# Start, path and attention turns of a four-layer cross-attention kernel rearranged

**Profile.** How to read it: one execution, slowest core, us unless ns; L and a number is a source line. 1 busy time by engine, 2 the same in 40 slices (tenths; PEclk the granted TensorE clock), 3 DMA queues, 4 the chain that set the end, 5 groups by cost and what they waited for, 6 DMA issues and landing times. The chain is left out here.

```text
span 995.2 us, 28553 instructions
## 1 busy us (share of the span) xinstructions
PE 838.3 (84%) x11485; PEld 630.4 (63%) x11485; DVE 728.3 (73%) x1701; ACT 572.3 (58%) x1319; POOL 439.8 (44%) x289
## 2 busy tenths in 40 slices
PE   2676997798469996789878999999999998968888
PEld 1556455686347676344556878878787876834567
DVE  4798776788745544788786859586776859889974
ACT  3471534567335553577686484756748483347774
POOL 3111212985057774487205353333526254529710
PEclk9697999999779997999978999999999999999999
DMA  7330000300511123000100101000000100000001
GB/s 221 87 125 1 1 1 25 153 2 2 213 52 53 53 51 107 1 1 2 51 4 2 29 3 28 3 29 4 29 23 8 29 3 3 3 1 1 2 2 43
DMA packets 26990, 36.16 MB, mean 36 GB/s; under 512 B 7563, under 2 KB 20300, under 8 KB 26094
## 3 DMA queue, kind: packets, MB, share of 16 engines
q1 hardware_dynamic: 21166, 27.92, 8.9%
q0 software_dynamic: 2496, 5.12, 1.9%
q10 hardware_dynamic: 3200, 1.31, 0.5%
HBM read 27.06 MB, written 7.27 MB: 35 GB/s over the span
## 5 line engine op out<-in xcount | busy, mean ns | idle before, releaser
L2178 DVE TENSOR_TENSOR soft_outs<-soft_expert_ps,soft_bias 128x512 f32<-128x512 f32 x128 | 87.3, 689 | 77.1 <-PE soft_expert_ps L1896 75.3
L1896 PE MATMUL soft_expert_ps<-soft_W,soft_slots 128*32 128x128 f32 x4096 | 126.3, 276 | 2.4 <-DVE soft_outs L2178 2.4
L1896 PEld LDWEIGHTS soft_expert_ps<-soft_W,soft_slots 128*32 128x32 f32 x4096 | 109.7, 111 | 21.5 <-issue 21.3
L1002 POOL TENSOR_TENSOR l_prob<-l_prob,l_inv 128x1024 f32<-128x1024 f32 x48 | 91.3, 1902 | 39.8 <-DVE l_inv L1156 39.4
L1988 ACT ACTIVATE soft_slots<-soft_slot_ps 128x512 f32<-128x512 f32 x128 | 69.4, 598 | 65.1 <-PE soft_slot_ps L1882 65.1
L2073 POOL TENSOR_TENSOR l_ring<-l_ring,soft_inv 128x1024 f32<-128x1024 f32 x15 | 35.1, 2370 | 103.5 <-DVE soft_inv L2171 54.6
L1141 DVE TENSOR_REDUCE l_under<-l_score 128x16 f32<-128x1024 f32 x48 | 58.6, 1222 | 27.1 <-PE l_score L1222 13.2
L1843 PE MATMUL soft_slot_ps<-phi,xnT 128*128 128x256 f32 x256 | 69.5, 409 | 7.8 <-ACT soft_spread L1976 4.7
L1105 ACT ACTIVATE l_probT<-l_turned 128x512 f32<-128x512 f32 x96 | 52.2, 594 | 33.8 <-PE l_turned L1031 33.8
L1031 PE MATMUL l_turned<-ident,l_prob 128*128 128x128 f32 x384 | 53.5, 283 | 21.0 <-POOL l_prob L1002 21.0
L1910 PE MATMUL soft_mix_ps<-soft_outs,soft_combT 128*32 128x128 f32 x2048 | 67.8, 273 | 2.1 <-DVE soft_acc L2194 2.1
(11 more groups left out here) (462 smaller groups left out, 2155.6 us busy)
## 6 DMA issues: line engine op xcount, KB each, us to landing
moe_w<-in_moe_W SPq DMA_DIRECT2D x2, 2048.0 KB, 10.0
soft_W<-in_soft_W SPq DMA_DIRECT2D x16, 256.0 KB, 2.8
kept<-early SPq DMA_DIRECT2D x1, 2048.0 KB, 6.3
l_keys<-in_moe_b SPq DMA_DIRECT2D x1, 2048.0 KB, 8.5
l_asked<-kept SPq DMA_DIRECT2D x1, 2048.0 KB, 13.3
ctxT<-in_ctxT SPq DMA_DIRECT2D x1, 1024.0 KB, 5.5
moe_rows<-xn_tok SPq DMA_DIRECT2D x4, 256.0 KB, 3.6
expert_rings<-moe_back SPq DMA_DIRECT2D x4, 256.0 KB, 5.5
```

The source lines that it names most:

```text
L1002: nc.gpsimd.tensor_tensor(prob[t % 4][:], prob[t % 4][:], inv[t % 2][:].unsqueeze(2).broadcast_to(S16), ALU.mult).then_inc(share_done, 1)
L1896: last = nc.tensor.matmul(expert_ps[c][32 * j:32 * j + 32, h, tt, :], slots[u % 3][:, h, tt, 128 * c + 32 * j:128 * c + 32 * j + 32], W[i ...
L2178: nc.vector.tensor_tensor(outs[u % 3][:, c].rearrange("p h t d -> p (h t) d"), expert_ps[c][:].rearrange("p h t d -> p (h t) d"), bias[i % ...
```

**Old kernel.**

- median of three runs: 997.29 us (996.39 to 999.38)
- the profiled execution's own time: 997.57 us
- its span in the profile: 995.2 us
- granted TensorE clock, mean: 0.952 of full speed
- TensorE busy: 838.3 us (84%)
- VectorE busy: 728.3 us (73%)
- ScalarE busy: 572.3 us (58%)
- GpSimd busy: 439.8 us (44%)
- 22.2 to 29.0 us (distances): TensorE busy: 6.31 us
- 173 to 241 us (rounds of the first attention): TensorE, VectorE, GpSimd busy: 59.12, 57.11, 54.94 us

**Task.**

```python
def _align_one(small, large):
    D = _pairwise_euclidean(small, large)
    R = _dtw_cost(D)                                   # 64 x 64 table of least costs
    i_idx, j_idx, valid = _backtrack(R, T_small, T_large)
    contrib = small[i_idx] * valid[:, None].astype(small.dtype)
    return jnp.zeros((T_large, d), dtype=small.dtype).at[j_idx].add(contrib)
# layer 0: x += align(context, layernorm(x));  x += bit_linear ffn(layernorm(x))
# layers 1, 2, 3: x += attention(layernorm(x), context);  x += expert ffn(layernorm(x))
```

**Change tried.** It has five parts.

1. `x` is loaded in four transfers, each with its own semaphore, and the constants in one; the statistics of a quarter begin when its transfer is in. The weights of the three attentions are issued at the start of `warp` instead. The squares of the context go from GpSimd in `first_norm` to ScalarE in `warp`. SyncE waits at the end of `first_norm` for `x` and the transposed context.
2. The path: instead of two comparisons and a product per half (VectorE), a middle and a squared reach are made from the two ends; VectorE subtracts the middle, ScalarE squares, VectorE compares. Columns are stored doubled, which turns one three-operand bf16 step into a subtraction.
3. `x` is added in the PSUM banks by four matmuls with the identity, ahead of the context rows; ScalarE copies the sum back.
4. In `warp` only the first four tiles get statistics; the other twelve are measured in `bit_ffn`.
5. In all three attentions a tile is turned a round later (i-3 for i-2). In the first one, from tile 4 on, the keys are spread by a copy of 32 partitions instead of a product over 128.

```diff
 def first_norm
             for dst, src, sem in core.first_loads:
                 sp.dma_start(dst, src).then_inc(sem, 16)
+            for g in range(G):
+                sp.wait_ge(core.loaded[f"x{g}"], 16)
+            sp.wait_ge(core.loaded["ctxT"], 16)
...
-            dve.wait_ge(core.loaded["x"], 16)
             for g in range(G):
+                dve.wait_ge(core.loaded[f"x{g}"], 16)
                 for t in range(4 * g, 4 * g + 4):
                     norm.statistics(t)
...
-            pool.wait_ge(core.loaded["ctxT"], 16)
-            for q in range(4):
-                own = slice(512 * q, 512 * q + 512)
-                nc.gpsimd.tensor_tensor(core.ctx_square[:, own], core.ctxT[:, own], core.ctxT[:, own], ALU.mult)
 def warp
         def _(sp):
+            for dst, src, sem in core.beside:
+                sp.dma_start(dst, src).then_inc(sem, 16)
             sp.wait_ge(cost_done, 2)
...
                 half = slice(1024 * k, 1024 * k + 1024)
+                nc.scalar.activation(core.ctx_square[:, half], ctxT[:, half], ACT.Square).then_inc(xsq_done, 1)
                 nc.scalar.activation(xsq[:, half], xnT[:, half], ACT.Square).then_inc(xsq_done, 1)
...
+            for g in range(G):
+                act.wait_ge(moved_done, g + 1)
+                if g == 0:
+                    act.wait_ge(measured, 1)
+                nc.scalar.activation(core.x[:, 4 * g:4 * g + 4, :], moved[g][:], ACT.Copy)
...
+            for g in range(G):
+                nc.tensor.matmul(moved[g][:].rearrange("p k d -> p (k d)"), core.ident,
+                                 core.x[:, 4 * g:4 * g + 4, :].rearrange("p t d -> p (t d)"), start=True, stop=False)
...
-            keep_busy(nc, core, dist_ps[0][:].rearrange("p b s -> p (b s)")[:, 0:128], 36)
+            keep_busy(nc, core, dist_ps[0][:].rearrange("p b s -> p (b s)")[:, 0:128], 10)
...
-            nc.vector.scalar_tensor_tensor(slant16, slant16, -0.5, columns, ALU.mult, ALU.add).then_inc(column_done, 1)
+            nc.vector.tensor_tensor(slant16, columns, slant16, ALU.subtract).then_inc(column_done, 1)
...
+            nc.vector.tensor_tensor(middle[:], entries[:], exits[:], ALU.add).then_inc(framed, 1)
+            nc.vector.scalar_tensor_tensor(reach[:], entries[:], 0.5, exits[:], ALU.add, ALU.subtract).then_inc(framed, 1)
+            dve.wait_ge(framed, 2)
+            nc.vector.tensor_tensor(reach[:], reach[:], reach[:], ALU.mult).then_inc(framed, 1)
...
-            for g in range(G):
-                dve.wait_ge(moved_done, g + 1)
-                xs = core.x[:, 4 * g:4 * g + 4, :]
-                nc.vector.tensor_tensor(xs, moved[g][:], xs, ALU.add).then_inc(added, 1)
...
+            dve.wait_ge(moved_done, 1)
+            for t in range(4):
+                last = nc.vector.bn_stats(stats[:, t, :], moved[0][:, t, :])
 def bit_ffn
-            nc.scalar.activation(std[:], meanvar[:, :, 1], ACT.Sqrt, bias=core.eps[:, 0:1]).then_inc(std_done, 1)
+            nc.scalar.activation(std[:, 0:4], meanvar[:, 0:4, 1], ACT.Sqrt, bias=core.eps[:, 0:1]).then_inc(std_done, 1)
             normalise(0)
+            act.wait_ge(var_done, 1)
+            nc.scalar.activation(std[:, 4:T], meanvar[:, 4:T, 1], ACT.Sqrt, bias=core.eps[:, 0:1]).then_inc(std_done, 1)
             take_in(0)
...
+            survey(4, 6)
+            deviate(0, slice(0, 4))
             normalise(0)
+            survey(6, 8)
             quantise(0)
             for t in range(4):
                 settle(t)
+            survey(8, T)
+            dve.wait_ge(stats_done, T - 4)
+            for t in range(4, T):
+                last = nc.vector.bn_aggr(meanvar[:, t, :], stats[:, t, :])
+            last.then_inc(var_done, 1)
+            deviate(1, slice(4, T))
             normalise(1)
 def attend
-                if there(i - 2):
-                    turn(i - 2, 0, turned_a, probT_a)
-                    turn(i - 2, 1, turned_b, probT_b)
+                if there(i - 3):
+                    turn(i - 3, 0, turned_a, probT_a)
+                    turn(i - 3, 1, turned_b, probT_b)
...
-                if there(i - 2):
-                    take_turned(i - 2, 0, turned_a, probT_a)
-                    take_turned(i - 2, 1, turned_b, probT_b)
+                if there(i - 3):
+                    take_turned(i - 3, 0, turned_a, probT_a)
+                    take_turned(i - 3, 1, turned_b, probT_b)
 def spread_sets
+    if t >= 4:
+        own = slice(32 * (t % 4), 32 * (t % 4) + 32)
+        return nc.gpsimd.tensor_copy(out[own], core.l1_keys[own, t // 4].rearrange("p j h d q -> p (j h d q)"))
 def build
-        load("x", core.x[:], a["x"].rearrange("(t h) s d -> (h s) t d", h=2))
-        load("consts", core.ident[:], a["ident"])
...
+        for g in range(G):
+            load(f"x{g}", core.x[:, 4 * g:4 * g + 4, :], by_token[:, 4 * g:4 * g + 4, :])
+            if g == 1:
+                load("consts", consts[:], a["consts"])
```

More of the change, by code:

```diff
@@ L281, in warp @@
         seen = st.sb("seen", [128, S], BF16)
-        exits = st.sb("exits", [128, 2, R])
+        exits, middle, reach = (st.sb(name, [128, 2, R]) for name in ("exits", "middle", "reach"))
         entries = st.sb("entries", [128, 2, R])
@@ L308, in warp @@
         exits_turned, within_done, path_done = st.sem("exits_turned"), st.sem("within_done"), st.sem("path_done")
-        moved_done, added, measured = st.sem("moved_done"), st.sem("added"), st.sem("measured")
+        moved_done, measured, framed, away_done = st.sem("moved_done"), st.sem("measured"), st.sem("framed"), st.sem("away_done")
         stats = xsq[:, 0:6 * T].rearrange("p (t n) -> p t n", n=6)
@@ L373, in _ @@
             nc.gpsimd.tensor_tensor(whole, table[ahead, R, 1:W], less, ALU.add).then_inc(whole_done, 1)
-            nc.gpsimd.tensor_tensor(slid, slid, core.less_half[ahead], ALU.mult).then_inc(meet_step, 1)
-            pool.wait_ge(meet_step, 3)
-            nc.gpsimd.tensor_tensor(leaving, slid, core.falling[ahead], ALU.add).then_inc(meet_step, 1)
+            nc.gpsimd.tensor_tensor(leaving, core.falling[ahead], slid, ALU.subtract).then_inc(meet_step, 1)
             low, mid = slice(64, 65), slice(32, 33)
@@ L443, in _ @@
             nc.scalar.activation(core.biases[:, 2, :], last_bias, ACT.Copy).then_inc(bias_taken, 1)
+            for k in range(2):
+                own = slice(8 * k, 8 * k + 8)
+                act.wait_ge(within_done, k + 1)
+                nc.scalar.activation(within[:, own, :], within[:, own, :], ACT.Square).then_inc(away_done, 1)
+            for g in range(G):
[3 more added lines that the diff above has]
+                nc.scalar.activation(core.x[:, 4 * g:4 * g + 4, :], moved[g][:], ACT.Copy)
         @block.tensor
@@ L454, in _ @@
                         tok = slice(128 * t + S * h, 128 * t + S * h + S)
[L455 to L458, removed]
+                        nc.tensor.matmul(dist_ps[k][S * h:S * h + S, t - 8 * k, :], ctxT[:, tok], xnT[:, tok], start=False, stop=False)
+                pe.wait_ge(xsq_done, 2 * k + 1)
+                for t in range(8 * k, 8 * k + 8):
+                    for h in range(2):
+                        tok = slice(128 * t + S * h, 128 * t + S * h + S)
+                        nc.tensor.matmul(dist_ps[k][S * h:S * h + S, t - 8 * k, :], core.ctx_square[:, tok], core.less_half[:],
+                                         start=False, stop=False)
+                pe.wait_ge(xsq_done, 2 * k + 2)
                 for h in range(2):
@@ L508, in _ @@
             nc.tensor.matmul(last_bias, core.ident[0:65, 0:65], core.biases[:, 2, :], start=False, stop=True).then_inc(bias_made, 1)
+            pe.wait_ge(values_done, G)
+            pe.wait_ge(early_taken, 16)
+            for g in range(G):
+                nc.tensor.matmul(moved[g][:].rearrange("p k d -> p (k d)"), core.ident,
+                                 core.x[:, 4 * g:4 * g + 4, :].rearrange("p t d -> p (t d)"), start=True, stop=False)
             pe.wait_ge(core.loaded["ways"], 16)
-            pe.wait_ge(carried, 2)
-            for n, ends in enumerate((exits, entries)):
+            pe.wait_ge(framed, 3)
+            for n, ends in enumerate((middle, reach)):
                 for h in range(2):
@@ L518, in _ @@
             pe.wait_ge(core.loaded["ctx"], 16)
-            pe.wait_ge(values_done, G)
-            pe.wait_ge(early_taken, 16)
             for g in range(G):
@@ L527, in _ @@
                         last = nc.tensor.matmul(moved[g][half, k, :], path[half, t, :], core.ctx_tok[half, t, :],
-                                                start=True, stop=True)
+                                                start=False, stop=k == 3)
                 last.then_inc(moved_done, 1)
-            keep_busy(nc, core, dist_ps[0][:].rearrange("p b s -> p (b s)")[:, 0:128], 36)
+            keep_busy(nc, core, dist_ps[0][:].rearrange("p b s -> p (b s)")[:, 0:128], 10)
         @block.vector
@@ L617, in _ @@
```

(83 more changed lines are left out.)

**Forecast.** The prediction took the kernel as a chain of blocks, so time saved inside one reaches the end; 8.5 + 8 + 0.5 + 0.7 = 17.7 us gave 979.5 us, 8 times in 10 between 972 and 987.

**After the run.** Run time went down by 2.4%.

The changed kernel takes 973.75 us, the median of four runs (972.14 to 974.31), against 997.93 us for the kernel before (996.39 to 999.38). The ratio is 0.9756 with a 95% interval of 0.9739 to 0.9773: 24.2 us, or 2.4%, faster.

The account below looks back on a forecast made before the run.

Parts of the forecast that it names:

- The start: First norm: with attention weights issued later, its block ends with the norm, so warp starts near 14 us, not 22.67; gain 8.5 us.
- The squares on ScalarE: In warp: the squares moved from GpSimd take ScalarE 2 us more, hidden behind TensorE's distances.
- The attentions: Three attentions: a later turn finds GpSimd's share done; rounds gain 5, 3 and 2.5 us, net 8 us.
- The limits of the later rounds: Attention rounds fall to the next engine limit: 4.1 us of 4.3, 3.9 of 4.2 and 3.7 of 3.9.
- draining one round later: End of the three attentions: turning a round later gives back about 2.5 us together.
- The lighter spread of the keys: First attention: the copy shortens GpSimd's early rounds of 5.0 us; counted within that attention's 5 us gain.
- The end of `warp`: Block ends some 3 us earlier, VectorE no longer adding x and measuring sixteen tiles; about 2.5 us return, net 0.5 us.
- The return through ScalarE's wait: After warp: ScalarE's take of the first turned tiles stands behind twelve tiles' statistics; about 2.5 us return.
- The cheaper bf16 step: In warp's path: the bf16 step becomes cheaper, gaining 0.7 us.
- The rival: Attentions: mix waits for ScalarE's copy, about 0.6 us in 48 rounds; with no start gain, about 1,010 us; slower 0.04.
- the later weights delay the cost table: In warp: later weight loads hold up the cost table, so the start gains nothing; part of the about 1,010 us case.

**Why the prediction was right in its direction and too small.**

The kernel became 24.2 us faster, 997.93 to 973.75 us. **The main cause is that the attentions turn a tile one round later**: with that alone put back the kernel took 986.68 us, 12.9 us more, and the rounds of the three attentions 14.3 us more. **The second is that the attention weights are issued after the first norm's block**: with that alone put back it took 981.65 us, 7.9 us more. Together that is 20.8 of the 24.2 us; the two were not undone in one kernel.

- *The start, forecast at 8.5 us, gave 7.6 us.* The step was that SyncE's issues, not the norm, ended the first block, and it holds: with the weights put back the norm still finished at 14.8 us and the next block began at 23.3 us. The norm's own gain (18.2 to 14.8 us; x in four transfers and GpSimd's squares gone were not undone apart) counts only because the issues went away too. The squares on ScalarE did hide: from the first work of `warp` to VectorE's first step on the distances it is 6.6 us, where it was 6.5 us. Three other kernels with the same first norm began `warp` at 14.4 to 14.5 us, which would make the gain 8.2 us.
- *The attentions, forecast at 8 us net, gave 15.6 us in the rounds and 0.3 us in the draining. This is the term that was mis-sized.* The wait was read rightly: TensorE had stood 32.1 us for GpSimd's share before its turns, and 0.4 us of it is left. The limits of the later rounds were right as well: over the last eight rounds the mean time from peak to peak went from 4.29 to 4.13 us, 4.18 to 3.97 us and 3.92 to 3.71 us. But these eight rounds gave only 1.3, 1.7 and 1.7 us. The six rounds after the second peak gave 5.2, 3.1 and 2.9 us: most of them fell from as much as 5.0 us to 3.5 us. TensorE has less to do there, as the first mix comes in the fifth round and the first output in the sixth, and the rounds now run at VectorE's own pace: peak, subtraction, sum and reciprocal follow each other without a pause (below, the third attention). The forecast took the later rounds' limit for nearly all rounds. It also charged 2.5 us for draining one round later, and this step was wrong: only the turn moved, while a tile is still mixed in round i-4 and put out in round i-5, so no round was added. From the last peak to the last statistics it was 15.3, 15.3 and 16.3 us and is 15.5 us in each attention.
- *The lighter spread of the keys was given part of the first attention's 5 us.* With the product put back the kernel took 973.28 us, the same within noise. In that trace the first attention was 0.9 us longer, and the 32 matmuls that open the block behind the second attention were 1.6 us shorter, by a higher granted clock. So beside the late turn the lighter spread is worth about 0.9 us, by one trace.
- *The end of `warp`, forecast at 0.5 us net (3 us gained, 2.5 us returned), lost 0.9 us in this trace (2.3 gained, 3.2 returned).* In three other kernels that have these two stretches unchanged it lay between 0.2 us gained and 2.2 us lost. The return through ScalarE's wait was seen: 1.9 us. Two things were not. The four matmuls that add x start only when ScalarE's last early copy is out, and they stand ahead of the path's matmuls in TensorE's program, so VectorE waits 2.54 us for the ends of the path, where it waited 0.62 us. And the first six matmuls of `bit_ffn` took 4.27 us, for 2.84 us. With all statistics left in `warp` the kernel took 972.82 us, the same within its interval.
- *The cheaper bf16 step, forecast at 0.7 us, gave 0.7 us*: the instruction took 1.38 us and takes 0.69 us, and from the table's last row to the scan behind that step it is 5.26 us for 5.96 us.
- *The rival, TensorE's mix waiting for ScalarE's copy of the tile just turned, did not come about*: it would have been 28.8 us in 48 rounds, and TensorE's weight loads for the mix waited 2.3 us in all for these copies, where they had waited 0.8 us. Nor did the later weights delay the cost table: from the first work of `warp` to the table's first row it is 20.4 us, where it was 20.6 us.

Fifteen microseconds within the filling rounds of the third attention, from the windows view (us, then the busy time of TensorE, its weight loads, VectorE, ScalarE and GpSimd, the clock, the DMA share and GB/s), before and after; VectorE was busy for 12.61 of 15 us and is busy for 14.72:

```profile
889.00:904.00 15.00, 11.18 (x97) 5.95 (x97) 12.61 (x16) 9.20 (x25) 12.11 (x7) 0.89 0.00 1
```

```profile
871.00:886.00 15.00, 11.63 (x121) 5.91 (x121) 14.72 (x18) 10.71 (x32) 12.64 (x7) 1.00 0.01 1
```

The bf16 step, from the timelines before and after:

```profile
65.00 1.38 DVE L610 SCALAR_TENSOR_TENSOR warp_leave<-warp_leave,warp_columns 128x1024 bf16<-128x1024 bf16 x1
```

```profile
57.26 0.69 DVE L626 TENSOR_TENSOR warp_leave<-warp_columns,warp_leave 128x1024 bf16<-128x1024 bf16 x1
```

VectorE's wait for the ends of the path before the change, from the timeline:

```profile
82.70 0.69 DVE L649 TENSOR_TENSOR warp_dist<-ways,warp_exits_ps 128x512 f32<-128x512 f32 x1 [0.62 <-PE warp_exits_ps L515]
```

The lines before the path after the change, from the timeline of VectorE and TensorE:

```profile
72.76 3.67 PE L525 MATMUL warp_moved<-x_tok,consts 128*128 128x512 f32 x8 [0.29 <-ACT early L430]
...
74.02 0.19 DVE L665 TENSOR_TENSOR warp_reach<-warp_reach 128x32 f32<-128x32 f32 x1
76.36 0.26 PE L533 MATMUL warp_exits_ps<-ways,warp_middle 128*32 128x16 f32 x8
...
76.75 1.28 DVE L671 TENSOR_TENSOR warp_dist<-ways,warp_exits_ps 128x512 f32<-128x512 f32 x2 [2.54 <-PE warp_exits_ps L533]
```

The reach is ready at 74.2 us, and TensorE reaches the path's matmuls at 76.36 us. An order with the path's matmuls first was not tried.

The stretch from the last peak of attention 2 to the first of attention 3 became 1.9 us longer, although the change touches nothing of it but the end of the attention. Some 1.6 us of that are the granted clock in the 32 matmuls that open the next block, at 1.00 before and 0.81 after:

```profile
492.24 7.42 PE L1843 MATMUL soft_slot_ps<-phi,xnT 128*128 128x256 f32 x32 [1.20 <-PEq L45]
```

```profile
473.16 9.01 PE L1887 MATMUL soft_slot_ps<-phi,xnT 128*128 128x256 f32 x32 [1.20 <-PEq L45]
```

The kernels with the weights issued first and with the statistics in `warp` took 9.02 us for these matmuls and 413.6 and 413.8 us for the stretch; those with the turns and with the product put back took 7.42 us, and 412.6 and 412.2 us (411.7 us before, 413.6 us after).

What stays open: why the clock falls there in some runs and not in others; the parts of the path, which were not undone one by one; and the filling at the end of `warp`, which the change cut from 36 to 10 matmuls and no run put back.

**What to carry to other kernels.**

On an engine that runs its program in order, an instruction that waits for the freshest result holds up all that stands behind it (32.1 us of waiting before the turns here); asking for a result one round older can free several engines at once. It costs nothing at the end if what uses that result keeps its own round, as the mix did here. Size such a change round by round and ask in each which engine is the next limit: the filling rounds leave TensorE less to do than the later ones, and the six of them gained three to five microseconds here where eight later rounds gained less than two. A barrier counts every engine, the one that only issues transfers too (7.9 us here), so look at what each engine does last before it, and do not count a saving on another engine until that one is out of the way.

**What the hardware showed that was not expected.**

The granted clock, from the windows view (us, busy time of each engine, then the clock, the DMA share and GB/s), first of the kernel before, then of the changed kernel, both around the same six matmuls:

```profile
100.90:103.90 3.00, 3.00 (x8) 1.44 (x9) 1.15 (x5) 2.97 (x6) 0.00 (x0) 1.00 0.00 0
```

```profile
92.00:96.40 4.40, 4.39 (x8) 2.00 (x9) 2.43 (x10) 3.04 (x6) 1.07 (x2) 0.67 0.01 2
```

A clock of 0.67 is the mean of a stretch that ran partly at the lower level (1.2 GHz) and partly at the full one (2.4 GHz); the six matmuls paid 1.4 us for it. Before the change the clock fell too, but in the 56 filling matmuls ahead of them: these took 4.91 us, at a clock of 0.64, and lasted until the tiles were ready to be turned. After the change they ran at full clock and were through in 3.29 us, and TensorE stood idle for 1.34 us before the turns and 2.44 us behind them. With the statistics in `warp` the second gap was 0.47 us and the clock still fell (0.62 from 91.4 to 94.3 us). In the other three kernels with this filling the six matmuls took 4.31 to 5.49 us. So filler that is counted in instructions ended too early once it ran at full clock; that this gap is what lets the clock fall is not shown, and a longer filling was not tried. The Trainium skill says on its page "TensorE: Matmul & The Clock Gate", section "Part 1: The HAM clock gate", that "the default state is throttled, and activity releases the throttle"; the traces agree, with 2.84 us for the six matmuls after an unbroken filling and 4.27 us after the gaps. The gap just before does not settle it alone: ahead of the 32 matmuls behind the second attention TensorE stood idle for 1.20 us both before and after the change, and they ran at 1.00 and at 0.81.

One issue of a transfer of 64 KB held SyncE for 6.15 us, with the transfers of the first norm under way, where the ones behind it took 0.43 us each; in the kernel before it was 4.22 us at the same place.
